# Attention scores from 32-row tiles, keys held once, and a new order of all engines in a turn

**Trace summary.** One profiled execution on the slowest core, in us unless ns is written; L12 is line 12 of the kernel. 1 busy time (PEld: TensorE's weight loads), 2 busy tenths in 40 slices (PEclk: granted clock), 3 DMA queues, 4 the chain that ended last, 5 costly groups with the idle time before them and its releaser, 6 DMA issues.

```text
span 526.5 us, 9557 instructions; the slowest of 8 cores (521.8 to 526.5 us)
## 1 busy us (share of the span) xinstructions
PE 476.1 (90%) x3618; PEld 445.6 (85%) x3618; DVE 349.3 (66%) x868; ACT 248.6 (47%) x608; POOL 122.0 (23%) x134
## 2 busy tenths in 40 slices
PE   6958898999999989999979888789998899999997
PEld 6948797988888879888869787789998888998996
DVE  2575888978879789688694576875555756742321
ACT  0335386585765865848658445133332333334000
POOL 4150413413416134143161001440010210200000
PEclk8977899999999999999997999899999999999999
DMA  8410000231401401312018715489999999979211
GB/s 217 137 46 2 1 1 3 60 108 31 114 27 46 123 18 45 109 32 92 1 46 220 247 46 186 144 280 292 269 290 287 295 294 293 283 202 286 88 54 35
DMA packets 20038, 70.40 MB, mean 134 GB/s; under 512 B 2392, under 2 KB 12744, under 8 KB 15800
## 3 DMA queue, kind: packets, MB, share of 16 engines
q1 hardware_dynamic: 19032, 68.57, 44.8%
q10 hardware_dynamic: 960, 1.22, 0.9%
HBM read 51.08 MB, written 6.08 MB: 109 GB/s over the span
## 4 chain that ended last, share of the span: by engine, by line
PE 45%; DMA 25%; DVE 15%; ACT 6%; issue 6%; POOL 1%; SPq 1%; DVEq 0%; ACTq 0%; POOLq 0%
DMA ein<-ys 17%; PE ps L1381 8%; PE ps L805 6%; DMA cys<-ys 6%; PE ps L747 5%; PE ps L393 4%; PE ps L468 4%; DVE tok_part L903 3%; ACT S L548 3%; DMA phiT<-in_phiT 3%; PE ps L454 3%; PE ps L422 2%; PE ps L779 2%; PE ps L433 2%; DVE ys L1347 2%
## 5 line engine op out<-in xcount | busy, mean ns | idle before, releaser
L1299 ACT ACTIVATE hid<-ps,b1T 128x128 f32<-128x128 f32 x192 | 53.1, 375 | 96.4 <-PE ps L1287 52.7
L548 ACT ACTIVATE S<-S,mn 99x99 f32<-99x99 f32 x192 | 61.9, 409 | 25.6 <-DVE mn L647 25.6
L1287 PE MATMUL ps<-wbuf,hid 128*128 128x192 f32 x384 | 66.5, 330 | 0.1
L1287 PEld LDWEIGHTS ps<-wbuf,hid 128*128 128x128 f32 x384 | 63.1, 193 | 0.5 <-issue 0.3
L1255 PE MATMUL ps<-xs,wbuf 128*128 128x128 f32 x384 | 50.2, 280 | 4.4 <-issue 4.4
L1255 PEld LDWEIGHTS ps<-xs,wbuf 128*128 128x128 f32 x384 | 45.7, 191 | 8.0 <-issue 6.0
L1347 DVE COPY ys<-ps 128x384 f32<-128x384 f32 x32 | 17.8, 558 | 49.6 <-DMA ein<-ys 38.6
L747 PE MATMUL ps<-xn2T,phiT 96*128 96x198 f32 x256 | 48.8, 339 | 0.6 <-ACT xn2T L512 0.6
L805 PE MATMUL ps<-xn,E 99*128 99x193 f32 x256 | 46.8, 330 | 1.9 <-ACT E L839 1.2
L709 POOL TENSOR_TENSOR k_rest<-qk_twice,k_high 32x594 fp32r<-32x594 f32 x22 | 29.5, 1342 | 69.1 <-ACT k_high L527 68.0
L747 PEld LDWEIGHTS ps<-xn2T,phiT 96*128 96x128 f32 x256 | 43.9, 194 | 1.0 <-ACT xn2T L512 0.8
(11 more groups left out here) (124 smaller groups left out, 881.3 us busy)
## 6 DMA issues: line engine op xcount, KB each, us to landing
wbuf<-in_w SPq DMA_DIRECT2D x32, 1152.0 KB, 11.2
ein<-xs SPq DMA_DIRECT2D x32, 192.0 KB, 2.9
wbuf<-in_xT SPq DMA_DIRECT2D x8, 594.0 KB, 6.3
combine_scratch<-Td SPq DMA_DIRECT2D x6, 792.0 KB, 4.9
CT_all<-combine_scratch SPq DMA_DIRECT2D x6, 792.0 KB, 7.7
ein<-ys SPq DMA_DIRECT2D x24, 193.0 KB, 8.6
cys<-ys SPq DMA_DIRECT2D x8, 193.0 KB, 8.5
out<-h_all SPq DMA_DIRECT2D x8, 148.5 KB
```

Of the source, the lines that this page charges most:

```text
L548: p = act.activation(s, s, ACT.Exp, bias=mn[:, t, n:n + 1], scale=-1.0)
L1287: mm = pe.matmul(ps[:, out_bank(p), u * EMB:(u + 1) * EMB], hid[p % 2][:, u, c, :], ew2[p % NW][:, u, c, :], start=(c == 0), stop=(c == HC ...
L1299: g = act.activation(hid[p % 2][:, u, m, :], ps[:, hidden_bank(p, u), m * 128:(m + 1) * 128], ACT.Gelu, bias=b1T[:, m, 2 * p + u:2 * p + u ...
```

**Timings so far.**

| | us |
|---|---|
| median of 3 runs | 527.32 |
| lowest and highest run | 524.65, 553.71 |
| the profiled execution | 528.25 |
| its span on core 3, the slowest | 526.5 |
| busy: PE, PEld, DVE, ACT, POOL | 476.1, 445.6, 349.3, 248.6, 122.0 |

**Task.**

```python
h = tok(x)                                   # patches @ W.T + b, class tokens, positions: (64, 198, 192)
n1 = layernorm(h)
q, k, v = split(n1 @ W_attn + b_attn)        # 12 heads of 16
scores = where(causal, q @ k.T / 4, -inf)
h = h + softmax(scores) @ v @ W_proj + b_proj
n2 = layernorm(h)
logits = n2 @ phi_n.T                        # 198 tokens x 1024 slots
D = softmax(logits, over tokens); C = softmax(logits, over slots)
Xs = D.T @ n2                                # 1024 slots of 192 features
Ys = gelu(layernorm(Xs) @ w1 + b1) @ w2 + b2 # 64 experts, hidden 384
out = h + C @ Ys
```

**Change tried.** Each head's scores are now made in its own strip of 32 rows of the array and go to its own bank, so keys need no block diagonal: k_high and k_rest are [128, 3, 198], rounded by one instruction of ScalarE, and the rest is subtracted by one of VectorE. GpSimd has no part in it, and nothing is cleared. Queries and keys go to banks 4 and 5, the embedding to bank 4 (6 for image 1), the fourth logits to bank 3. Values are made after the first scores of their own turn (a.v). All orders are new; m.spread, m.combine (the exponential of the combine weights) and the pool's subtraction ahead of it now come in the turn of their own dispatch. wbuf2 and wbuf3 have memory of their own and are loaded in turns 2 and 3; pairs 0, 1, 4 and 5 in turn 7's part.

```diff
-        k_high = sbp(phase_a, "k_high", [128, GROUPS, HG, TOK], F32R)
+        k_high = sbp(phase_a, "k_high", [128, GROUPS, TOK], F32R)
...
 # pe_att.scores
+                    wait_past(pe, PT_copied, i * GROUPS)
+                    wait_past(pe, h2_ready, i)
...
-                for k, keys in enumerate((k_high, k_rest)):
-                    pe.matmul(ps[0:TT, 0, 0:HG * TE], qT[:, j, 0:TT], keys[:, j, :, 0:TE],
-                              start=(k == 0), stop=(k == 1))
-                for k, keys in enumerate((k_high, k_rest)):
-                    for g in range(0, HG, 2):
-                        mm = pe.matmul(ps[0:TT, 1 + g // 2, :].rearrange("p (g t) -> p g t", g=2)[:, :, 0:TOK],
-                                       qT[:, j, TT:TOK], keys[:, j, g:g + 2, :], start=(k == 0), stop=(k == 1))
+                for lo, n, qs in ((0, TE, slice(0, TT)), (TE, TOK, slice(TT, TOK))):
+                    for k, keys in enumerate((k_high, k_rest)):
+                        for g in range(HG):
+                            head = slice(32 * g, 32 * (g + 1))
+                            mm = pe.matmul(ps[0:TT, g, lo:lo + n], qT[head, j, qs], keys[head, j, 0:n],
+                                           start=(k == 0), stop=(k == 1))
...
 # act_att.qk
-                for g in range(HG):
-                    act.activation(head_keys(k_high, g), qk_twice[32 * g:32 * (g + 1), 1, :, :],
-                                   ACT.Copy).then_inc(k_high_ready, 1)
+                act.activation(k_high[:, :, :], qk_twice[:, 1, :, :], ACT.Copy).then_inc(k_high_ready, 1)
...
 # dve_att.k, after qT
+                dve.wait_ge(k_high_ready, i + 1)
+                dve.tensor_tensor(k_rest[:, :, :], qk_twice[:, 1, :, :], k_high[:, :, :], ALU.subtract
+                                  ).then_inc(k_split, 1)
...
-        PE_ORDER = ["a.s0", "n.spread", "n.x3", "e.embed0", "a.s1", "e.embed1", "m.turn2", "a.s2", "m.l0", "a.p0",
+        PE_ORDER = ["a.s0", "a.v", "n.x3", "a.s1", "e.embed0", "m.turn2", "e.embed1", "a.s2", "m.l0", "m.l1", "m.l2",
...
 # run_pool
-                pool_k(pool, i + 1)
...
 # SyncE
+                    if i in range(2, OWN):
+                        load_w(sp, i)
...
-                        load_w(sp, 2)
+                        load_w(sp, OWN)
...
-                        load_w(sp, 3)
+                        load_w(sp, OWN + 1)
...
-                for p in range(KEPT, NW):
+                for p in range(OWN + 2, NW):
```

More of the change, by code:

```diff
@@ L54, in vit_tower @@
     NW = 6
-    KEPT = 4
+    OWN = 4
     QUARTERS = 4
@@ L100, in vit_tower @@
         wbuf = [sb("wbuf0", [128, 2 * WIDE]), sb("wbuf1", [128, max(2 * KC * TOK, 2 * WIDE)])]
+        wbuf += [sb(f"wbuf{u}", [128, 2 * WIDE]) for u in range(2, OWN)]
         h2_all = sb("h2_all", [TT, B, 2, EMB])
@@ L417, in qk @@
                     pe.wait_ge(xn1T_copied, i + 1)
-                    wait_past(pe, PT_copied, i * GROUPS)
+                    wait_past(pe, v_copied, i)
+                o = ps[:, 4 + j // 2, (j % 2) * TOK:(j % 2 + 1) * TOK]
                 for c in range(2):
                     n = FC + 1 - c
-                    mm = pe.matmul(ps[:, j, 0:TOK], wqk[0:n, c, j, :], xn1T[0:n, c, :], start=(c == 0), stop=(c == 1))
+                    mm = pe.matmul(o, wqk[0:n, c, j, :], xn1T[0:n, c, :], start=(c == 0), stop=(c == 1))
                 mm.then_inc(qk_ready, 1)
@@ L614, in k @@
                 wait_past(dve, S_ready, i * GROUPS)
-                if i == 0:
-                    dve.wait_ge(keys_cleared, 2)
-                dve.wait_ge(qk_spread, i + 1)
-                for g in range(pool_heads(i), HG):
-                    dve.wait_ge(k_high_ready, i * HG + g + 1)
-                    sp_ = dve.tensor_tensor(head_keys(k_rest, g), qk_twice[32 * g:32 * (g + 1), 1, :, :],
-                                            head_keys(k_high, g), ALU.subtract)
-                sp_.then_inc(k_split, 1)
                 dve.wait_ge(q_high_ready, i + 1)
@@ L693, in norm2 @@
                 s_.then_inc(xn2_ready, 1)
-        def pool_heads(i):
-            return 1 if i == 0 else 3
-        def pool_heads_through(i):
-            return 1 + 3 * i
-        def pool_k(pool, i):
-            wait_past(pool, S_ready, i * GROUPS)
-            pool.wait_ge(qk_spread, i + 1)
-            for g in range(pool_heads(i)):
-                pool.wait_ge(k_high_ready, i * HG + g + 1)
-                pool.tensor_tensor(head_keys(k_rest, g), qk_twice[32 * g:32 * (g + 1), 1, :, :],
-                                   head_keys(k_high, g), ALU.subtract).then_inc(k_split_pool, 1)
-                pool.wait_ge(k_split_pool, pool_heads_through(i) - pool_heads(i) + g + 1)
         def pool_rstd(pool, i, mv, ve, rs, mv_ready, ve_ready, rs_ready, reader):
@@ L741, in logits @@
                         wait_past(pe, xs_ready, i * 4)
-                if k == 3:
-                    pe.wait_ge(v_copied, min(i + 2, B))
+                if k == 3 and i < LAST:
+                    pe.wait_ge(S_masked, (i + 2) * GROUPS * 2)
                 for j in (2 * k, 2 * k + 1):
@@ L754, in tokmax_turn @@
                 pe.wait_ge(tpart_ready, i + 1)
+                if i < LAST:
+                    pe.wait_ge(E_ready, 2 * i + 1)
                 for t in range(2):
@@ L939, in vit_tower @@
                    "z.d3", "z.x2"]
-        ACT_LAST = ["n.spread", "a.s0", "n.x3", "m.turn2", "m.before", "a.s1", "m.l0", "a.p0", "a.s2", "m.l1", "a.p1",
+        ACT_LAST = ["a.s0", "m.turn2", "a.s1", "m.l0", "a.p0", "a.s2", "m.l1", "a.p1",
                     "m.l2", "m.l3", "a.p2", "m.dturn", "m.x0", "m.x1", "m.x2", "z.turn2", "m.x3", "z.l0", "z.l1",
@@ L1042, in run_act @@
                     act_moe.rows(act, i - 1, int(s[3]))
-                elif s == "m.before":
-                    if i >= 2:
-                        act_moe.combine(act, i - 2)
+                elif s == "m.combine":
+                    act_moe.combine(act, i - 1)
                 elif s == "m.dturn":
@@ L1137, in run_pool @@
                                    ALU.add).then_inc(hb_ready, 1)
-            if "m" in parts and i < LAST:
-                pool_combine(pool, i - 1)
+            if "a" in parts:
+                pool_rstd(pool, i, mv2, ve2, rs2, mv2_ready, ve2_ready, rs2_ready, xn2_ready)
         def move_xs(sp, i, k):
@@ L1166, in vit_tower @@
         BATCHES = [range(0, 4), range(4, GE)] + [range(j * GE, (j + 1) * GE) for j in range(1, SJ)]
-        wbuf += [sb(f"wbuf{u}", [128, 2 * WIDE]) for u in range(2, NW)]
+        wbuf += [sb(f"wbuf{u}", [128, 2 * WIDE]) for u in range(OWN, NW)]
         ew1 = [w[:, 0:WIDE].rearrange("p (c f) -> p c f", c=3) for w in wbuf]
```

65 lines of the change are left out of this document (27 added, 38 removed).

**Forecast.** TensorE was taken to bound the steady turn. Turn 1's scores at 59.5, plus 29.6 for turn 1, 5 x 30.9 and 254.5 for the rest, give a span of 498.1; with 1.75 it is 500 us, range 490 to 514.

**Outcome.** The kernel now needs 2.7% less time.

The changed kernel takes 512.75 us (median of 4 runs, 510.22 to 513.17) beside 527.11 for the kernel before: ratio 0.973, 95% interval 0.968 to 0.978, so 2.7% faster. Some executions fall into a slower state, in which the cores of one die run at a lower clock (here the 553.71 of the kernel before): the ratios, and the medians of the experiments, leave them out. The range (490 to 514) holds the time, the forecast of 500 is 12.8 us too low. The profiled execution took 513.17; its span is 511.4 on core 6, and cores 5 and 7 have nearly the same.

A forecast was written before the change was run, and what follows sets the result against it.

The forecast's parts named there:

- Score price: Sixteen strip matmuls of a score group on TensorE: 0.55 us instead of 1.10, with 0.15 of it for changing tilings.
- The rivals at float32's price and at the issue rate: Score matmuls stream at float32's price, or decoding takes 62 ns each: scores save nothing, 512 us; shared chance 0.19.
- The rival of strips in turn: The four strips of the scores don't overlap: 2.9 us a group, 549 us; chance 0.04.
- the first rival: Narrow float32r score matmuls cost float32's price: turn bound at 32.7 us, 512.5 us; chance 0.19, shared with issue.
- The new waits in a steady turn: TensorE stops 0.65 us ahead of the turned logits for the spread, 0.1 ahead of the projection; maximum's wait gone.
- The steady turn: Turns 2 to 6, bound by TensorE: 30.9 us each instead of 34.85.
- the 0.6 us of matmul ends: In a steady turn, TensorE busy time running on into four old stops, taken off as going with them: 0.6 us.
- Scores begin at about 26.1: In turn 0, keys ready sooner on ScalarE and VectorE let the first scores start at 26.1 instead of 30.09.
- The way to turn 1's scores: At the end of turn 0, the keys let turn 1's scores begin at 59.5 instead of 62.45.
- Turn 1: The turn after turn 0, lacking one dispatch step of 1.3 us: 29.6 us.
- Weights at 0: Two more weight pairs loaded early for the experts gain nothing, as pairs 4 and 5 weren't late: 0 us.
- Turn 7: 3 us less: In turn 7, shorter scores and a second norm free of GpSimd's subtraction turn the last probabilities 3 us sooner.

The follow-up runs named there:

- the doubled groups: The changed kernel with every group's sixteen score matmuls issued twice: 520.88 us, ratio 0.985 to the kernel before.
- both kernels with lists of their own for turn 0: The changed kernel with separate step orders for turn 0: 504.96 us with fillers unchanged, 501.88 us with fillers in that order's gaps.

**Why the prediction was right in its sign and 12.8 us too low.**

Core 6 beside my sum: the first scores are 3.2 us later than I had them, turn 0 3.7 longer, turn 1 3.7 longer, turns 2 to 6 2.3 longer together, the rest 0.5. That is 13.3, the span of 511.4 against 498.1. By cause, as an estimate from the points below: 5.0 is the time of fillers, 3.1 the slow clock in turn 1, 2.9 the steady turns' error (turn 1's part with them), and the rest is the later start of the first scores and 0.5 at the end.

- **Score price: right.** 0.54 us against 0.55, and its two parts were 0.36 and 0.18 against 0.38 to 0.40 and 0.15. The rivals at float32's price and at the issue rate fell: sixteen matmuls in 0.54 us are 34 ns each. The Trainium skill, TensorE: Matmul & The Clock Gate, Step-by-step: what each phase is for, gives about 62 ns a matmul where the sequencer's microcode decodes. The trace is below that, with 34 ns and, in the doubled groups, 22. The rival of strips in turn (2.9 us) fell too. The time of 512.75 is the very number of the first rival, by another cause: the turn tells them apart, 31.35 and not 32.7. So it is luck that the range holds the time, as the terms that failed are not among its rivals.
- **The new waits in a steady turn: right.** A stop of 0.61 us ahead of the turned logits with the spread as releaser (0.65 forecast), no wait for the tokens' maximum, none of a microsecond at the first scores of a steady turn.
- **The steady turn: 0.45 us low.** The term that failed is the 0.6 us of matmul ends which I took off TensorE's busy time because they ran on into old stops. Busy time went from 32.40 to 30.83 in the one turn and 30.72 in the next, which is nearly my 30.75 without that term; with 0.61 of stops it is the measured 31.4. They were real work, or at least they didn't go with the stops.
- **Turn 0: the step that failed is the fillers' own time, which the sum had at nothing.** "Scores begin at about 26.1" followed the keys alone. They were ready here at 27.6 (VectorE's subtraction ends at 27.59), and TensorE was in the embedding of image 1 and in twelve filler records until 29.26. In the kernel before, the same work ended at 28.43 (26.93 and 1.50) and lay hidden, as the keys came later still. The two sets inside turn 0 cost another 3.55 (1.50 and 2.05). Without any fillers, the same order comes to my marks on core 0: first scores at 25.95 for 26.1, the turn of the next image's normed rows at 39.54 for 40, turn 1's scores at 58.49 for 59.5 (57.3 to 61.1 on the eight cores). Part of the 3.2 us is the core too: the first scores of the changed kernel begin at 26.6 to 29.3 on its eight cores.
- **The way to turn 1's scores was another, and the fit of 59.5 without fillers is luck.** I let the keys end turn 0. In the changed kernel they are ready at 62.74 (VectorE's subtraction, 61.97 and 0.77), and the scores wait until 66.33 for the residual sum behind the projection (the stop of 0.74 ahead of them, released by h_all). I also priced the steps by their distances in steady turns. But the new order puts the queries and the projection of turn 0 behind a stop of 8 and one of 1.9 us, and TensorE comes out of these at the 1.2 GHz level: queries cost 1.9 us more, the projection 1.9. Held warm, the same order comes in ahead of my 59.5, at 54.6 to 58.9.
- **Turn 1: the clock, also at nothing in the sum.** 33.30 us for 29.6. On the cores that came out warm it is 30.20, so 3.1 is the clock (the values 1.3 us more, and the embedding behind them) and 0.6 the error of the steady turn. Five of the eight cores have it (33.3 to 33.8).
- **The two terms together.** Taking the old fillers out gave 6.5 us, filling the stops instead 7.3. The fillers had been placed for the old order and moved with the step names, not with the gaps. That the kernel so filled takes 498.91, beside my 500, is luck in part: its turn 0 is shorter than I had it, its steady turns are longer. The gain in the turns held in its mechanism.
- **Weights at 0: right.** With the early loads undone the time is 512.35.
- **Turn 7: 3 us less, not borne out.** On core 6 it is 49.15 us to the experts' start against 51.37, 2.2 less. But on cores 1 to 4 it is 51.4 to 51.7, as long as in the kernel before (50.2 to 53.1 on its eight cores). In the kernels of the new order it is mostly near 49 or near 51.5, and goes with the granted clock (last section). So the 2.2 us are that of one form of turn 7, and no run explains which core gets it.

Left open is how the 2.35 us of tiles and short keys divide: the scores' price gives 1.7, and the 0.98 us wait for the weighed values is shown, but the two weren't tried apart.

**What to carry to other kernels.**

A new order changes where TensorE stands still, and with it the clock behind each stop. Behind many of the stops of 2 to 8 us in these traces the next step ran at the slow level, so price such a step both ways and carry the clock into the next turn. Filler matmuls belong to a gap of the timeline, not to a step of the program, and their own time belongs in the sum. When the order changes, place them anew: at the old places they cost 6.5 us here, in the gaps they gained 7.3 over none, together as much as the rest of the change (13.8 against 14.4 us). And when an input comes sooner, check where the engine that reads it stands by then.

**What the runs showed of the hardware.**

- Narrow float32r matmuls of 32 rows in four strips stream at 22 ns each (100 and 198 columns) behind one another, 0.36 us for sixteen. A group by itself took 0.54 us, 0.18 more, from the last step before it to the next. Their order over strips and banks made no difference (turns of 31.35 to 31.48 us).
- A VectorE operation of 0.17 us (128x7) took 1.26 in the moment in which a GpSimd subtraction began.
- Behind turn 0's gap of some 8 us the granted clock was 0.50 for the next 6.7 us; with the gap filled it was 0.80 over the gap and 1.00 for the 3.6 us behind it. The cores part in turn 7 too: to the experts it is 49.15 at a clock of 0.97 on core 6 of the changed kernel, and on core 3:

```profile
253.60:305.14 51.54, 44.63 (x338) 41.10 (x338) 31.16 (x79) 28.78 (x66) 6.84 (x10) 0.90 0.46 143
```

The work is the same and the length 2.4 us more, with the lower clock. Why a core falls into one or the other form no run shows: in both kernels with lists of their own for turn 0, all eight cores have the long one (51.4 to 51.8 us at 0.90).
